# Macaron layer on one core: the attention's row normalisations move from VectorE to ScalarE, and ScalarE's tables are loaded by hand

### What does this kernel compute?

```python
def _layernorm(x, eps=1e-05):
    m = jnp.mean(x, axis=-1, keepdims=True)
    v = jnp.var(x, axis=-1, keepdims=True)
    return (x - m) / jnp.sqrt(v + eps)
...
x = x + 0.5 * _L0_ffn_ref(_layernorm(x), gate, up, down, topk_idx, topk_weight)
x = x + _L0_attn_ref(_layernorm(x), Wqkv, b_qkv, Wout, b_out)   # causal, ALiBi bias, softmax
x = x + 0.5 * _L0_ffn_ref(_layernorm(x), gate, up, down, topk_idx, topk_weight)
```

### Which lines change?

Both normalisations become ScalarE activations with a scale (inverse deviation) and a bias (minus mean times inverse deviation); GpSimd works out that bias with two more small operations on 128x4 values. The steps at which they stand change too. On ScalarE the first batch is written out ahead of the loop.

```diff
@@ inverse_deviation
     g.tensor_scalar(rstd[:, 0, :], st[:, :, 7], EPS, None, ALU.add).then_inc(done, 1)
-    g.wait_ge(done, turn * 2 + 1)
+    g.tensor_scalar(rstd[:, 2, :], st[:, :, 6], -1.0, None, ALU.mult).then_inc(done, 1)
+    g.wait_ge(done, turn * 4 + 2)
     g.tensor_tensor(rstd[:, 0, :], rstd[:, 0, :], rstd[:, 1, :], ALU.pow).then_inc(done, 1)
+    g.wait_ge(done, turn * 4 + 3)
+    g.tensor_tensor(rstd[:, 2, :], rstd[:, 2, :], rstd[:, 0, :], ALU.mult).then_inc(done, 1)
@@ route and moe, scalar
+                a.preload_act_table_set("silu_and_others")
@@ attend
-    DONE_AT = {3: 0, 4: 1, 6: 2, 8: 3}
-    ROW_AT, LOW_AT = {5: 0, 6: 1, 8: 2, 9: 3}, {12: 0, 13: 1, 14: 2, 15: 3}
+    DONE_AT = {3: 0, 4: 1, 6: 2, 9: 3}
+    ROW_AT, LOW_AT = {1: 0, 3: 1, 6: 2, 10: 3}, {12: 0, 13: 1, 14: 2, 15: 3}
@@ attend, scalar
+                def normed(out, src, which, t):
+                    return a.activation(out, src, ACT.Identity, bias=rstd[:, which, 2, t:t + 1],
+                                        scale=rstd[:, which, 0, t:t + 1])
...
                         for n in range(HG * TB):
                             probability(bk, u, g, n)
...
+                            if g == 0 and n in DONE_AT and not (whole(b) and b == 0):
+                                finish(b - 1, DONE_AT[n])
+                            if g == 1 and n in ROW_AT and not last:
+                                row(bk, b + 1, ROW_AT[n])
...
+                a.preload_act_table_set("natural_log_exp_and_others")
...
-                with a.Fori(0, B - 1) as b:
+                batch(0)
+                with a.Fori(1, B - 1) as b:
                     batch(b)
                 batch(B - 1)
+                for t in range(TB):
+                    finish(B - 1, t)
@@ attend, vector
-                def normed(out, src, which, t):
-                    return v.tensor_scalar(out, src, st[:, which, t, 6:7], rstd[:, which, 0, t:t + 1],
-                                           ALU.subtract, ALU.mult)
...
-                            if g == 0 and i in DONE_AT and not (whole(b) and b == 0):
-                                finish(b - 1, DONE_AT[i])
-                            if g == 1 and i in ROW_AT and not last:
-                                row(bk, b + 1, ROW_AT[i])
```

More of the change, by code:

```diff
@@ L887, in attend @@
         x2 = sb("x2", [P, TB, D])
-        st, rstd = sb("st", [P, 2, 4, 8]), sb("rstd", [P, 2, 2, 4])
+        st, rstd = sb("st", [P, 2, 4, 8]), sb("rstd", [P, 2, 3, 4])
         s_spare_v, s_spare_g, s_spare_s = (tb["spare"][e] for e in "vgs")
@@ L998, in inverse @@
                 def inverse(b, which, mom, rd):
+                    if which:
+                        g.wait_ge(s_n2, b * TB + 1)
+                        g.sem_inc(s_spare_g, 1)
+                    elif not (whole(b) and b == 0):
+                        g.wait_ge(s_xn, b * TB)
+                        g.sem_inc(s_spare_g, 1)
                     g.wait_ge(mom, b + 1)
@@ L1258, in high, with row, finish @@
                                  bias=bqk[:, n * DC + g4:n * DC + g4 + 1]).then_inc(s_qc, 1)
+                def normed(out, src, which, t):
+                    return a.activation(out, src, ACT.Identity, bias=rstd[:, which, 2, t:t + 1],
+                                        scale=rstd[:, which, 0, t:t + 1])
+                def row(bk, b, t):
+                    if t == 0:
+                        a.wait_ge(s_rd, b * 4 + 4)
+                    if not bk.first:
+                        a.wait_ge(s_n2o[t], stored(b - 1, t))
+                    normed(xn[:, t, :], xt[:, t, :], 0, t).then_inc(s_xn, 1)
+                def finish(b, t):
+                    if t == 0:
+                        a.wait_ge(s_rd2, b * 4 + 4)
+                    if whole(b) and b == B - 1:
+                        a.wait_ge(s_n2o[t], stored(b, t))
+                    normed(xn[:, t, :], x2[:, t, :], 1, t).then_inc(s_n2, 1)
                 def rows_high(bk, b, some):
@@ L1300, in batch @@
                 def batch(b):
-                    last, bk = whole(b), Bank(b)
+                    last, bk = whole(b) and b == B - 1, Bank(b)
                     for g in range(NG):
@@ L1318, in batch @@
                         values(bk, range(1, TB))
+                a.preload_act_table_set("natural_log_exp_and_others")
                 bk = Bank(None)
                 a.sem_inc(s_e, 1)
+                a.sem_inc(s_n2, 1)
                 def piece_high(*some):
@@ L1336, in _ @@
                 a.activation(bqk[:, 0:DC], bqk[:, 0:DC], ACT.Copy, scale=SCALE).then_inc(s_bq, 1)
-                rows_high(bk, 0, range(TB))
+                row(bk, 0, 0)
+                for t in range(TB):
+                    if t + 1 < TB:
+                        row(bk, 0, t + 1)
+                    rows_high(bk, 0, (t,))
                 piece_high(*range(RY, 8))
@@ L1445, in output @@
                     ins.then_inc(s_mom2, 1)
[L1447 to L1453, removed]
                 def batch(b):
@@ L1480, in _ @@
                 bk = Bank(None)
-                v.sem_inc(s_n2, 1)
                 v.sem_inc(s_ct, 2)
@@ L1493, in _ @@
                 piece_low(*range(RY))
[L1494 to L1498, removed]
+                for t in range(TB):
+                    row_low(bk, 0, t)
                 piece_low(*range(RY, 8))
@@ L1516, in _ @@
                     batch(b)
-                for t in range(TB):
-                    finish(B - 1, t)
 def macaron(nc, x, idx, wk, w, wqkv, bqk, bvo, wout, const, bias, out):
```

### What did one profiled run look like?

The page is one execution under the profiler, slowest core; times in us unless marked ns, Lnnn a source line. Parts: engine busy times, 40 slices in busy tenths (PEclk is TensorE's granted clock), DMA queues, the critical chain, the costliest instruction groups (busy, mean ns, idle before and its releaser), DMA issues. The chain is left out here.

```text
span 2634.7 us, 66110 instructions
## 1 busy us (share of the span) xinstructions
PE 2393.4 (91%) x12293; PEld 1813.3 (69%) x12294; DVE 1319.5 (50%) x3650; ACT 1514.2 (57%) x3761; POOL 1323.2 (50%) x1292
## 2 busy tenths in 40 slices
PE   0699999999999579998999989995899999999998
PEld 0588888888888345665655656553788888888886
DVE  8655555555533335546455454552455555555432
ACT  5666666666655335445454454542666666666654
POOL 3256655555555215445454444544465555555554
PEclk9899999999999779999999999997899999999999
DMA  8677777787710323334333343331678777878600
GB/s 311 206 180 174 192 183 171 174 196 181 177 22 0 94 73 89 97 87 115 101 87 96 86 116 101 87 86 50 183 175 202 173 172 171 194 182 187 123 1 0
DMA packets 180758, 348.81 MB, mean 132 GB/s; under 512 B 46696, under 2 KB 97768, under 8 KB 179539
## 3 DMA queue, kind: packets, MB, share of 16 engines
q0 software_dynamic: 75968, 148.61, 27.1%
q1 hardware_dynamic: 93456, 189.91, 24.4%
q10 hardware_dynamic: 11266, 9.61, 1.3%
HBM read 227.68 MB, written 117.44 MB: 131 GB/s over the span
## 5 line engine op out<-in xcount | busy, mean ns | idle before, releaser
L564 PE MATMUL f_psg<-f_wh,f_xh 128*128 x1272 | 531.3, 418 | 5.3 <-DVE f_idle L725 5.3
L564 PE MATMUL f_psg<-f_wh,f_xl 128*128 x1272 | 501.3, 394 | 0.0
L564 PE MATMUL f_psg<-f_wl,f_xh 128*128 x1272 | 498.4, 392 | 0.0
L507 POOL DMA_INDIRECT f_xg<-xn_rows,f_it x318 | 355.4, 1118 | 176.1 <-issue 68.8
L515 POOL DMA_INDIRECT out<-f_ob,f_it x159 | 253.7, 1596 | 259.9 <-ACT f_ob L661 104.1
L515 POOL DMA_INDIRECT x_rows<-f_ob,f_it x159 | 254.7, 1602 | 257.3 <-ACT f_ob L661 86.3
L1408 DVE CUSTOM_DVE_ANT_0 a_psa<-a_psa,cst 128x384 f32<-128x384 f32 (+3 forms) x512 | 247.0, 503 | 252.9 <-PE a_psa L1126 250.5
L661 ACT ACTIVATE f_ob<-f_pso,f_wcol 128x512 f32<-128x512 f32 x318 | 219.4, 690 | 188.9 <-issue 105.7
L1281 ACT ACTIVATE a_pt<-a_psb 128x256 f32<-128x256 f32 (+3 forms) x512 | 214.1, 438 | 197.1 <-PE a_psb L1189 191.8
L1024 POOL TENSOR_TENSOR a_pt<-a_pt 128x256 f32<-128x256 f32 (+2 forms) x384 | 267.1, 734 | 117.5 <-PE a_psc L1154 111.2
L732 DVE TENSOR_TENSOR f_xl<-f_psx,f_xh 128x512 fp32r<-128x512 f32 x318 | 219.9, 692 | 132.2 <-ACT f_xh L642 94.0
(11 more groups left out here) (194 smaller groups left out, 4338.1 us busy)
## 6 DMA issues: line engine op xcount, KB each, us to landing
f_wraw<-w_in SPq DMA_DIRECT2D x128, 768.0 KB
a_stq<-a_qk SPq DMA_DIRECT2D x128, 144.0 KB
a_stk<-a_qk SPq DMA_DIRECT2D x128, 144.0 KB
r_xt<-x_in SPq DMA_DIRECT2D x8, 1024.0 KB, 14.4
xn_rows<-r_xt SPq DMA_DIRECT2D x8, 1024.0 KB, 17.2
a_xt<-x_rows SPq DMA_DIRECT2D x8, 1024.0 KB, 5.4
a_x<-x_rows SPq DMA_DIRECT2D x8, 1024.0 KB, 5.5
out<-a_x POOLq DMA_DIRECT2D x8, 1024.0 KB, 4.9
```

What stands on the lines that cost most here:

```text
L507: g.indirect_dma_start(xg[:, n % XB, :], None, xn_d, bass.IndirectOffsetOnAxis(it[:, n:n + 1], 0), bounds_check=tok_max, oob_is_err=False) ...
L564: mm = pe.matmul(psg[:, j, :], x[:, j, k, :], w[:, cols], start=(k == 0 and n == 0), stop=(k == DC - 1 and n == 2))
```

### How long did it take before?

| what | before |
| --- | --- |
| time, median of 3 runs | 2629.16 us (2627.96 to 2638.16) |
| span of the profiled execution | 2634.7 us |
| TensorE busy, whole span | 2393.4 us (91%) |
| stretch 1067 to 1842 us (attention): PE / DVE / ACT / POOL busy | 695.7 / 390.4 / 373.8 / 364.2 of 775 us |
| ScalarE table loads in attention | 32 before Ln, 32 before Exp of the inverse, 7 before a batch's first probability; 1.283 us each |
| `row` on VectorE (line 1375, from `xt`) | 28 in the loop, 20.8 us, 744 ns each |
| `finish` on VectorE (line 1375, from `x2`) | 32, 17.2 us, 545 ns each |
| same shape on ScalarE (line 1263, 128x512 Copy) | 598 ns each |

### Did it help?

The edit cost 0.85% of the run time.

| | before | changed |
| --- | --- | --- |
| time, median | 2633.66 us (2627.96 to 2638.92, 4 runs) | 2654.01 us (2653.23 to 2655.59, 4 runs) |
| ratio, changed to before | | 1.0085, 95% interval 1.0064 to 1.0105 |
| span of the profiled execution | 2634.7 us | 2652.5 us |
| stretch 1067 to 1842 us: PE / DVE / ACT / POOL busy | in the table above | 699.9 / 362.4 / 328.3 / 363.2 us |

The kernel became slower, by about 0.85%. VectorE and ScalarE both have less to do than before (28.3 us and 48.1 us less busy time over the whole execution), and the time still rose.

A forecast was written before the change was run, and what follows sets the result against it. TensorE was taken to bound the attention. From 2629 us, minus 4 for table loads, minus 6 for unit 1, plus 8 for later sums in unit 0, the forecast was 2627 us, no change, range 2612 to 2643 us.

The forecast's parts named there:

- TensorE bounds the attention and the table loads lie off its path: Attention: TensorE busy 695.7 of 775 us; nearly all of ScalarE's 71 removed table loads, 91 us, run while it is idle.
- the 4 us that were to come back: Table loads on the path: about 1.3 us at each of two waits in the last batch, 1 us in the expert stages.
- Unit 1 gains 6 us over seven batches, as VectorE is relieved: Attention, unit 1: normalisation leaving VectorE, which lags a little there, saves an estimated 0.8 us a batch, 6 us over seven.
- The last normalised row comes at 1196 and the additions end at 1205.5 on the clock of the old trace: Unit 0: last row ends at 1196 on ScalarE, its store having begun at 1192.9 before; GpSimd's twelve additions end near 1205.5.
- The sums come 1.2 us later, 8 us over seven batches, and that is all that the chain costs: Unit 0: GpSimd adds only after the last row's store, so TensorE's sums and the Ln come 1.2 us later, 8 us in all.
- No gain of unit 0 is left over: Attention, unit 0: relieving VectorE could give at most 1.1 us a batch, but the later sums eat that gain.
- The way to the other side: GpSimd's chain costs 3 us a batch and ScalarE's 64 added activations delay scores: 2645 us; slower by over 0.5%: chance 0.17.

### Why was the prediction wrong?

The main cause of the measured outcome: each batch of the attention is worked through in four units, and in unit 0 GpSimd issues four stores of normalised output rows ahead of its twelve additions of probability tiles, and TensorE's column sums wait for those additions. With the last of the four row tiles normalised by ScalarE, behind ten probabilities and two wide activations, the additions started 13.1 us after the unit's first scores in place of 9.3 us. TensorE's sums in unit 0 came 12.0 us later over batches 1 to 6 and 4.4 us later in batch 7, and the products behind them took 4.0 us and 2.3 us more: 22.8 us against the kernel before, of which unit 1 gave 6.9 us back. With the four stores moved behind the additions the kernel took 2634.3 us in place of 2654.0 us; with the output rows back on VectorE 2630.8 us. The unchanged kernel took 2630.5 us beside them. With nothing but the last row tile normalised four steps later on VectorE it took 2662.5 us, against 2631.1 us beside it.

**TensorE bounds the attention and the table loads lie off its path.** Right. With the hand-loaded tables alone on the kernel before it took 2627.5 us against 2630.5 us (ratio 0.9984, 0.9967 to 1.0002), though 70 of the attention's 71 loads had gone. Only the 4 us that were to come back can't be told from nothing: in the changed kernel the units 1 to 3 of the last batch gained nothing (+0.2 us), with the tables alone they took 3.0 us more in the profiled run, and the wait ahead of the first output product went from 5.59 us before to 4.77 us with the tables alone, 0.8 us where 1.3 us were expected.

The Trainium skill, "ScalarE: Activation LUTs", section "What ACT_TABLE_LOAD costs", gives 1283 ns for a load, which the trace shows, and about 2.66 us with a drain for every switch to another set. Here the trace differs, and the measurement decides. ScalarE's timeline of the kernel before, from the end of one function to the start of the other:

```profile
1162.98 0.60 ACT L1288 ACTIVATE a_ct<-a_psw 128x512 f32<-128x512 f32 x1
1163.60 1.28 ACT L1290 ACT_TABLE_LOAD   x1
1164.89 0.63 ACT L1290 ACTIVATE a_ct<-a_ct 128x512 f32<-128x512 f32 x1
```

From 1163.58 to 1164.89 the switch took 1.31 us in all.

**Unit 1 gains 6 us over seven batches, as VectorE is relieved.** Right: 6.1 us in the scores, 6.9 us with the products behind. It comes with the input rows: unit 1 reached its sums after 19.96 us before, 19.91 us with the tables alone, and 19.04 us with the tables, the input rows on ScalarE and the output rows left on VectorE. In this last kernel, though, the products behind the sums of units 0 and 1 took 6.4 us more than before, and its time was that of the kernel before (2630.8 against 2630.5 us): the gain was there and did not reach the total. Why these products slow down was not tried.

**The last normalised row comes at 1196 and the additions end at 1205.5 on the clock of the old trace.** Right as well, though it stands behind ten probabilities and not nine (it follows step 9, counted from 0). The row ended at 1198.07 in a trace whose unit began 2.10 us later, so at 1195.97, and the additions at 1207.69 - 2.10 = 1205.6. The normalisation itself took 0.81 us, where ScalarE's plain copy of that shape takes 598 ns. The Trainium skill, "ScalarE: Activation LUTs", section "What ACT_TABLE_LOAD costs", has 186 ns and 0.833 ns an element for an activation with immediate scale and bias, and about 93 ns more for each operand that points to a value per partition. For 512 elements, and a scale and a bias that both point, that makes an estimate of 0.80 us; by that rule, the trace agrees (806 ns median).

**The sums come 1.2 us later, 8 us over seven batches, and that is all that the chain costs.** Here it failed: the mechanism was the right one, the term was mis-sized, 22.8 us in place of 8. The later sums alone were 16.4 us, twice the term, and 6.3 us stood behind them. Three things were missing.

- The delay was too short. The additions were to end at 1205.5, and TensorE's sums of batch 2 had started at 1203.98 before: that is 1.5 us and not 1.2. Batch 2 was besides the slowest of its kind (19.76 us to its sums; batches 3 to 6 took 19.37 to 19.41 us). The sums came 2.0 us later on average: 12.0 us over six batches.
- All seven batches got the same price. The last one prepares no next batch, and its unit 0 took 16.86 us to its sums before, where TensorE waited for GpSimd already, 0.66 us. The delay had no slack to use up: 4.4 us.
- Nothing was put down for the products behind the sums. In the last batch they took 2.3 us more, at a mean granted clock of 0.54 in place of 1.00; with the output rows back on VectorE they took 3.19 us, as before, so this goes with the late row. In the six batches ahead of it they took 0.66 us more each, but 0.41 us of that remained with the output rows back on VectorE, where TensorE did not wait for GpSimd. So about 1.5 of these 4.0 us go with the late row; the rest comes with another part of the change, and which one stays open.

**No gain of unit 0 is left over.** Right: with the output rows on ScalarE and the stores moved behind the additions unit 0 reached its sums after 18.98 us in place of 19.42 us, a gain of 0.4 us, but in the changed kernel GpSimd ended last in unit 0 of every batch from the second on.

**The way to the other side** named was this very chain at 3 us a batch, with ScalarE holding up TensorE's scores on top, 2645 us. The chain took 3.25 us a batch (22.8 over 7, with the products behind the sums). ScalarE held up nothing that matters: with its list unchanged and the stores moved the loss was gone. So the likeliest case, 2627 us, and the top of the range, 2643 us, both lay too low, by 27 and 11 us. With 22.8 for 8 the sum alone would have been 2642 us; part of the rest is the start value, 2629 us, where the median of four runs is 2633.7 us, and part the 4 us of the tables, of which little shows. Single runs of the kernel before scatter from 2625.5 to 2638.9 us and those of the changed one from 2653.2 to 2655.6 us. In the 25 runs of the kernel before on one chip the shorter ones had the higher mean granted clock: 0.962 to 0.965 in the three shortest (up to 2626.3 us), 0.957 to 0.959 in the three longest (from 2636.5 us); the four of the changed kernel all had 0.953. Why the clock varies so unequally stays open, and so do the last few us between the 17.8 us by which the two profiled spans differ and the 20 us of the medians.

### What carries over to other kernels?

Before an operation moves to another engine, ask who waits for its result and what stands behind that waiter in its own list: here a tile that only a later stage reads held up a store, and the store held up work on the critical path. Price such a delay in each kind of pass, the last one above all, as a pass with less work can have less slack: here 0.66 us of wait before the change in the last batch, where batch 2 had 1.7 us to spare. And look for the cheap repair first: an order in the waiting engine's list that puts the urgent work ahead of the store brought back 20 us without touching the engines that were changed. Last, read a gain in the total and not in one unit alone: with the output rows back on VectorE 6.4 us were won in unit 1 and 6.4 us lost in slower products behind the sums.

### What did the runs show of the hardware?

What stood behind a wait of TensorE differed with the clock ahead of it. In the last batch, with a wait of 0.66 us ahead of the sums of unit 0 and a granted clock of 1.00, the products behind them took 3.18 us; with a wait of 5.07 us they took 5.50 us at 0.54. In batches 1 to 6 the clock was at 0.50 over the 3 us ahead of the sums of unit 0 in the kernel before, with the output rows back on VectorE and in the changed kernel alike. There, among the three kernels that hold the change, what was lost behind the sums of unit 0 came back behind those of unit 1: both together took 9.6, 9.2 and 9.1 us, so the wait cost no more than its length there (mean us of one profiled run each; unit 1 over batches 0 to 6):

| kernel | TensorE's wait for GpSimd, unit 0 | behind unit 0 | behind unit 1 |
| --- | --- | --- | --- |
| before | none | 4.40 | 4.21 |
| changed, output rows back on VectorE | none | 4.81 | 4.77 |
| changed | 2.0 to 2.6 | 5.07 | 4.09 |
| changed, last row tile three steps later | 4.2 to 4.5 | 5.67 | 3.41 |

In the changed kernel the stretch behind unit 1 took about 4.8 us in batches 0, 2, 4 and 6 and 3.2 us in batches 1, 3 and 5, with the same instructions: the granted clock was 0.64 in a slow one (1231.50 to 1236.30 us) and 1.00 in a quick one (1121.88 to 1125.05 us). Why they take turns stays open.

An activation of 128x512 took 598 ns with neither scale nor bias per partition, 690 ns with a scale per partition, and 0.81 us with both.
